# x in five chunks instead of four, with the fp32 tiles as a chunk of their own

**Profile.** The page is one execution under the profiler, slowest core; times in us unless marked ns, Lnnn a source line. Parts: engine busy times, 40 slices in busy tenths (PEclk is TensorE's granted clock), DMA queues, the critical chain, the costliest instruction groups (busy, mean ns, idle before and its releaser), DMA issues.

```text
span 179.3 us, 4045 instructions
## 1 busy us (share of the span) xinstructions
PE 171.0 (95%) x1462; PEld 139.3 (78%) x1462; DVE 144.4 (81%) x307; ACT 118.4 (66%) x205; POOL 19.5 (11%) x32
## 2 busy tenths in 40 slices
PE   7999999999999999999999999999999999999950
PEld 3445463888888888888888888888888888888840
DVE  1798899899996734978969679799593979999783
ACT  2276946799955629399269793890996859737340
POOL 0032300312122100000210000004000000040211
PEclk9999999999999999999999999999999999999997
DMA  5988680799999974800002000000200000003001
GB/s 150 404 192 146 93 177 24 234 213 211 213 215 202 208 128 122 355 0 2 4 0 117 0 0 0 0 0 0 117 0 4 0 4 2 0 0 122 30 29 59
DMA packets 5646, 16.92 MB, mean 94 GB/s; under 512 B 1264, under 2 KB 2048, under 8 KB 5504
## 3 DMA queue, kind: packets, MB, share of 16 engines
q0 software_dynamic: 2304, 8.39, 25.0%
q1 hardware_dynamic: 3328, 8.34, 13.0%
HBM read 23.01 MB, written 2.11 MB: 140 GB/s over the span
## 4 chain that ended last, share of the span: by engine, by line
PE 79%; DVE 12%; DMA 2%; issue 2%; ACT 2%; POOL 1%; POOLq 0%; DVEq 0%
PE gcn L948 15%; PE gcn L950 15%; PE att L964 15%; PE att L958 15%; PE att L960 15%; DVE r_lo L640 3%; DMA x_t<-in_xT 2%; PE att L881 2%; DVE x_parts L526 2%; ACT x_parts L372 1%; DVE peaks_x L537 1%; PE att L851 1%; DVE w_lo L551 1%; POOL top_x L318 1%; DVE x_t L701 1%
## 5 line engine op out<-in xcount | busy, mean ns | idle before, releaser
L958 PE MATMUL att<-r_hi,f_hi 128*128 128x257 f16 x256 | 61.6, 273 | 0.0
L960 PE MATMUL att<-r_lo,f_hi 128*128 128x256 f16 x256 | 61.5, 272 | 0.0
L948 PE MATMUL gcn<-r_hi,adj 128*128 128x258 f16 x256 | 60.0, 273 | 0.0
L950 PE MATMUL gcn<-r_lo,adj 128*128 128x258 f16 x256 | 59.8, 272 | 0.0
L500 DVE SCALAR_TENSOR_TENSOR f<-f,cap,adj 128x512 f32<-128x512 f32 x64 | 45.0, 746 | 18.0 <-ACT f L353 16.5
L964 PE MATMUL att<-r_hi,f_lo 128*128 128x257 f16 x256 | 44.9, 273 | 0.0
L353 ACT ACTIVATE f<-sl_wide,expo_b 128x512 f32<-128x512 f32 (+1 forms) x64 | 42.5, 714 | 0.7 <-DMA sl_wide<-sl_dram 0.7
L509 DVE TENSOR_TENSOR f_lo<-f,f_hi 128x1024 f16<-128x1024 f32 x32 | 39.0, 1220 | 3.5 <-ACT f_hi L360 2.7
L360 ACT CAST f_hi<-f 128x1024 f16<-128x1024 f32 x32 | 33.1, 1036 | 10.3 <-PE att L964 6.0
L964 PEld LDWEIGHTS att<-r_hi,f_lo 128*128 128x128 f16 x256 | 24.9, 97 | 3.5 <-DVE f_lo L509 0.3
L950 PEld LDWEIGHTS gcn<-r_lo,adj 128*128 128x128 f16 (+1 forms) x256 | 25.0, 98 | 3.3
(11 more groups left out here) (119 smaller groups left out, 144.1 us busy)
## 6 DMA issues: line engine op xcount, KB each, us to landing
adj<-in_adjT POOLq DMA_DIRECT2D x16, 512.0 KB, 7.5
x_r<-in_xrows SPq DMA_DIRECT2D x1, 2048.0 KB, 7.8
out_dram<-x_r SPq DMA_DIRECT2D x3, 512.0 KB, 2.7
x_t<-in_xT SPq DMA_DIRECT2D x2, 512.0 KB, 6.1
sl_wide<-sl_dram SPq DMA_DIRECT2D x1, 768.0 KB, 5.1
x_t<-in_xT SPq DMA_DIRECT2D x1, 640.0 KB, 7.7
w_f<-in_w SPq DMA_DIRECT2D x1, 512.0 KB, 4.9
out_dram<-x_r SPq DMA_DIRECT2D x4, 128.0 KB, 1.8
```

What stands on the lines that cost most here:

```text
L948: nc.tensor.matmul(gcn[it][:, 0:GC], a, r_hi[:, jt, G0:RC], start=(jt == 0), stop=False, skip_group_check=True)
L950: return nc.tensor.matmul(gcn[it][:, 0:GC], a, r_lo[:, jt, G0:RC], start=False, stop=(jt == JT - 1), skip_group_check=True)
L958: nc.tensor.matmul(att[it][:, 0:HC], f, r_hi[:, jt, 0:HC], start=(jt == 0), stop=False, skip_group_check=True)
L960: nc.tensor.matmul(att[it][:, 0:D], f, r_lo[:, jt, 0:D], start=False, stop=False, skip_group_check=True)
```

**Starting point.**

- time, median of 3 runs: 181.49 us (181.31 to 181.72)
- the profiled execution: 181.37 us, span 179.3 us
- TensorE matmul busy: 171.0 us, 95% of the span
- VectorE busy: 144.4 us, 81%
- ScalarE busy: 118.4 us, 66%
- GpSimd busy: 19.5 us, 11%
- granted TensorE clock, mean: 0.994
- chain that ended last: TensorE 79%, VectorE 12%, DMA 2%, ScalarE 2%, GpSimd 1%

**Computes.**

```python
attn_a = sigmoid(concat([adj @ x, x], 1) @ Wa.T + ba)
attn_b = sigmoid(concat([adj @ x, x], 1) @ Wb.T + bb)
h = x @ W_sa
s_left, s_right = h @ a_sa[0, :256], h @ a_sa[0, 256:]
e = where(adj != 0, exp(-leaky_relu(s_left[:, None] + s_right[None, :], 0.01)), 0)
x_a = (e / (sum(e, 1, keepdims=True) + 1e-5)) @ h
x_b = adj @ (x @ W_gcnb) + b_gcnb
out = layernorm(x + sigmoid(attn_a * x_a + attn_b * x_b))
```

**Change tried.** x comes in five chunks of 2, 2, 3, 4 and 5 tiles instead of four of 3, 4, 4 and 5. Chunk 0 holds the two fp32 tiles only; its high half is made on ScalarE ahead of that of chunk 3, and its low half on VectorE behind tile 5. Its peak goes over partitions on GpSimd instead of TensorE, and the peaks of chunks 3 and 4 share one GpSimd call. VectorE makes the high half of chunk 1. TensorE has nine warm-up products in a row instead of eight and one.

```diff
@@ -46,15 +46,14 @@
 LEAK = 0.01
 EPS_SUM = 1e-5
 EPS_VAR = 1e-5
-CUT = (0, 3, 7, 11, 16)
+CUT = (0, 2, 4, 7, 11, 16)
 NC = len(CUT) - 1
 RAW = 2
 S6_AFTER = 11
 COLS_AFTER = 8
 EXPO_AFTER = 10
 ROW_AFTER = 12
-WARM = 8
-BRIDGE = 1
+WARM = 9
 LEAD = 8
 TAIL = 7
 GCN_BESIDE = {0: 2, 2: 3}
@@ -230,7 +229,7 @@
         block = ctx.enter_context(nc.Block())
 
         r_banks = [att[0], att[1], gcn[0], gcn[2], gcn[3], att[2], att[3]]
-        sum_x, sum_w = gcn[2][:, 0:1], gcn[3][:, 0:1]
+        sum_w = gcn[3][:, 0:1]
         v_cols = gcn[1][:, 0:2 * KT]
         sl_turn = gcn[1][0:JT, 0:P]
 
@@ -318,10 +317,12 @@
                 nc.gpsimd.partition_all_reduce(top_x[:, c:c + 1], peaks_x[:, c:c + 1], P,
                                                MAXABS).then_inc(top_x_done[c], 1)
 
-            top_of_x(1)
+            for c in range(3):
+                top_of_x(c)
             load_adj(0)
-            top_of_x(2)
-            top_of_x(3)
+            for c in (3, 4):
+                pool.wait_ge(peak_x_done[c], 1)
+            nc.gpsimd.partition_all_reduce(top_x[:, 3:5], peaks_x[:, 3:5], P, MAXABS).then_inc(top_x_done[3], 1)
             load_adj(1)
             pool.wait_ge(peak_6_done, 1)
             nc.gpsimd.partition_all_reduce(top_w[:, 1:2], peaks_w[:, 1:2], P, ADD).then_inc(top_6_done, 1)
@@ -378,20 +379,22 @@
                                      accum_out=peaks_x[:, c:c + 1]).then_inc(peak_x_done[c], 1)
 
             sum_of_x(1)
+            sum_of_x(2)
             act.wait_ge(scale_w_set, 1)
             for k in range(KT):
                 nc.scalar.activation(w_hi[:, k, :], w_f[:, k, :], ACT.Copy,
                                      scale=scale_w[:, 0:1]).then_inc(wh_done, 1)
-            x_high(1)
-            sum_of_x(3)
             x_high(2)
+            sum_of_x(4)
+            x_high(0)
+            x_high(3)
 
             act.wait_ge(r_down_set, 2)
             for t in range(JT):
                 act.wait_ge(r_done, t + 1)
                 nc.scalar.activation(halves(r_hi, t), r_bank(t), ACT.Copy, scale=down(t)).then_inc(rh_done, 1)
                 if t == 1:
-                    x_high(3)
+                    x_high(4)
                     act.wait_ge(v_done, 1)
                     nc.scalar.copy(w6[:, :, 4:6], v_cols.rearrange("p (k c) -> p k c", k=KT)).then_inc(v_copied, 1)
                 if t == ROW_AFTER - 1:
@@ -543,7 +546,7 @@
                 return nc.vector.tensor_scalar(scale, scale, XTOP, XTOP / TINY, ALU.mult, ALU.min)
 
             def scale_of_x(c):
-                dve.wait_ge(top_x_done[c], 1)
+                dve.wait_ge(top_x_done[min(c, 3)], 1)
                 scale_of(scale_x[:, c:c + 1], top_x[:, c:c + 1]).then_inc(scale_x_set[c], 1)
 
             def w_low(k):
@@ -556,33 +559,30 @@
             dve.wait_ge(w_loaded, 16)
             nc.vector.tensor_reduce(peaks_w[:, 0:1], w_f[:], AX.XY, ALU.max,
                                     apply_absolute_value=True).then_inc(peak_w_done, 1)
-            dve.wait_ge(top_x_done[0], 1)
-            nc.vector.reciprocal(scale_x[:, 0:1], sum_x).then_inc(scale_x_set[0], 1)
-            dve.wait_ge(scale_x_set[0], 1)
-            nc.vector.tensor_scalar(x_hi[:, cols(0)], x_t[:, cols(0)], scale_x[:, 0:1], None,
-                                    ALU.mult).then_inc(xh_done[0], 1)
+            scale_of_x(0)
             dve.wait_ge(top_w_done, 1)
             nc.vector.reciprocal(scale_w[:, 0:1], sum_w).then_inc(scale_w_set, 1)
-            nc.vector.tensor_scalar(top_x[:, 0:1], sum_x, XTOP, None, ALU.mult).then_inc(sums_kept, 1)
             nc.vector.tensor_scalar(top_w[:, 0:1], sum_w, XTOP, None, ALU.mult).then_inc(sums_kept, 1)
-            x_low(0)
             scale_of_x(1)
+            dve.wait_ge(scale_x_set[1], 1)
+            nc.vector.tensor_scalar(x_hi[:, cols(1)], x_t[:, cols(1)], scale_x[:, 1:2], None,
+                                    ALU.mult).then_inc(xh_done[1], 1)
+            scale_of_x(2)
             dve.wait_ge(scale_w_set, 1)
             w_low(0)
             w_low(1)
-            peak_of_x(2)
             x_low(1)
-            scale_of_x(2)
-            dve.wait_ge(sums_kept, 2)
-            dve.wait_ge(top_x_done[3], 1)
+            peak_of_x(3)
+            x_low(2)
+            scale_of_x(3)
             link(nc.vector.tensor_reduce(top_x[:, NC:NC + 1], top_x[:, 0:NC], AX.X, ALU.max))
             link(scale_of(scale_x[:, NC:NC + 1], top_x[:, NC:NC + 1]))
             nc.vector.tensor_scalar(r_down[:, 0:NC], top_x[:, 0:NC], scale_x[:, NC:NC + 1], RDOWN / XTOP, ALU.mult,
                                     ALU.mult).then_inc(r_down_set, 1)
             nc.vector.tensor_scalar(r_down[:, NC:NC + 1], scale_w[:, 0:1], scale_x[:, NC:NC + 1], RDOWN, ALU.mult,
                                     ALU.mult).then_inc(r_down_set, 1)
-            x_low(2)
-            scale_of_x(3)
+            x_low(3)
+            scale_of_x(4)
 
             def small_peak():
                 dve.wait_ge(v_loaded, 16 * 3)
@@ -645,7 +645,9 @@
                 if t == 3:
                     small_split()
                 if t == 4:
-                    x_low(3)
+                    x_low(4)
+                if t == 5:
+                    x_low(0)
                 if t == 6:
                     unscale_tiles()
                 if t == COLS_AFTER:
@@ -837,13 +839,8 @@
 
             pe.wait_ge(warm_set, 1)
             pe.wait_ge(ones_set, 2)
-            for total in (sum_x, sum_w):
-                nc.tensor.matmul(total, ones[:], least[:], start=True, stop=False, skip_group_check=True)
+            nc.tensor.matmul(sum_w, ones[:], least[:], start=True, stop=False, skip_group_check=True)
             zeros(WARM)
-            pe.wait_ge(peak_x_done[0], 1)
-            nc.tensor.matmul(sum_x, ones[:], peaks_x[:, 0:1], start=False, stop=True,
-                             skip_group_check=True).then_inc(top_x_done[0], 1)
-            zeros(BRIDGE)
 
             def raw_product(t):
 
@@ -893,23 +890,18 @@
                 return ins
 
 
-            pe.wait_ge(xh_done[0], 1)
-            pe.wait_ge(xl_done, 1)
-            for t in range(RAW, CUT[1]):
-                for i in (0, 2, 1):
-                    ins = x_product(t, i, 1)
-                ins.then_inc(r_done, 1)
-            pe.wait_ge(sums_kept, 2)
-            pe.wait_ge(xh_done[1], 1)
-            for i in range(3):
-                if i == 2:
-                    pe.wait_ge(xl_done, 2)
-                for t in range(CUT[1], CUT[2]):
-                    ins = x_product(t, i)
+            for c in (1, 2):
+                pe.wait_ge(xh_done[c], 1)
+                pe.wait_ge(sums_kept, 1)
+                for i in range(3):
                     if i == 2:
-                        ins.then_inc(r_done, 1)
+                        pe.wait_ge(xl_done, c)
+                    for t in range(CUT[c], CUT[c + 1]):
+                        ins = x_product(t, i)
+                        if i == 2:
+                            ins.then_inc(r_done, 1)
             small_weights()
-            for t in range(CUT[2], JT):
+            for t in range(CUT[3], JT):
                 if t >= len(r_banks):
                     pe.wait_ge(rl_done, t - len(r_banks) + 1)
                 if t in CUT:
@@ -917,7 +909,7 @@
                 x_product(t, 0)
                 x_product(t, 1)
                 if t in CUT:
-                    pe.wait_ge(xl_done, chunk(t) + 1)
+                    pe.wait_ge(xl_done, chunk(t))
                 x_product(t, 2).then_inc(r_done, 1)
                 if t == S6_AFTER:
```

**After the run.** The edit cost 0.58% of the run time.

The kernel after took 182.92 us in the median of eleven runs (181.78 to 183.55), before 181.66 us (181.31 to 182.05): ratio 1.0058 with a 95% interval of 1.0039 to 1.0077, so 0.6% slower and clear of the noise. The profiled execution took 181.88 us with a span of 179.9 us, one of the shortest of the eleven; its trace can show only the part of the loss that all executions share. In five of the eleven the mean granted clock of TensorE was 0.979 to 0.981, and these took 183.07 us and more; in the other six it was 0.988 to 0.996, and their median is 182.35 us.

A forecast was written before the change was run, and what follows sets the result against it. VectorE's chain was taken to set the small columns, hence TensorE's transpose and the end. Small columns 0.8 - 0.45 = 0.35 us later gave 181.8 us, between 181.2 and 182.3; faster 0.22, same 0.38, slower 0.40.

The forecast's parts named there:

- The end moves with the transpose.: Behind the projection stage TensorE runs without a gap, so the end moves with that stage's last wait, the transpose (0.45 us).
- The weights and the raw product come earlier.: At the start, chunk 0 is 128 KB smaller: weights land some 0.3 us earlier, raw product at 5.8 us instead of 6.57.
- So the reciprocal of the weight scale comes 0.75 us earlier.: Early on VectorE's chain: the reciprocal of the weight scale, at 8.61 us before, comes some 0.75 us earlier.
- The first low half comes 0.45 us earlier.: On VectorE's chain, about 0.3 us of the early gain is eaten; the first low half, before at 17.04, comes 0.45 us earlier.
- The late split and the fifth unscale cost 0.8 us ahead of the small columns.: On VectorE ahead of the small columns: chunk 0's low split behind tile 5, about 0.7 us, and a fifth unscale, about 0.1.
- The wait of the small products ends sooner than the transpose's,: On TensorE, the small products also wait for chunk 0's late low split, but this ends before the transpose's wait; no size given.
- The way to the other side: the call for two peaks is not held up and the early chain wins over 1.1 us.: GpSimd's two-peak call runs unhindered, the early chain wins over 1.1 us, more than the late split costs: about 181.1 us; faster 0.22.

**Why the prediction was wrong.**

The forecast was 181.8 us, between 181.2 and 182.3; measured were 182.92 us against 181.66 before, ratio 1.0058 (1.0039 to 1.0077). Slower was the likeliest side of the forecast, by a little (0.40 against 0.38 for the same time), but the size was missed: about 0.3 us of loss were forecast and 1.26 us measured.

The main cause is the low split of chunk 0, moved behind tile 5 on VectorE. It costs in two ways. On VectorE's chain it delays the small columns, and so the transpose and all behind it. And TensorE, which needs this low half for the small products (64 narrow products, of 12 and 6 columns, for the attention columns), stands 0.61 us ahead of them; in 14 of 38 executions the mean granted clock was 0.979 to 0.981, and two traces at such a clock, one of this kernel and one of an edited one with the same wait, show the clock fall to half behind that wait and these products, for about 3 us. With the late split left out the kernel took 181.51 us where before took 181.53 and the unchanged kernel 182.29, all side by side on one chip, and no execution had the low clock. With only the 0.61 us wait filled by products of zeros it took 181.92 us, again without a fall. So there the chain cost 181.92 - 181.51 = 0.41 us and the fall 182.29 - 181.92 = 0.37 us of the median. The second of these is not clear of the noise, as the ratios to before, 1.0023 (1.0009 to 1.0038) and 1.0048 (1.0023 to 1.0073), overlap; it fits that the unchanged kernel's nine executions without the low clock had a median of 182.02 us, close to 181.92.

In the comparison over eleven runs the six executions without a fall had a median of 182.35 us, 0.69 us over before, about the 0.67 us by which the transpose came later. With five others at 183.07 us and more, the median of all eleven became the longest of those six, 182.92 us, an execution at a clock of 0.996 whose length nothing here explains.

Point by point:

- *The end moves with the transpose.* Right where the clock stays up. In all nine traces without a fall, before and the edited kernels among them, the span ends 151.3 to 151.5 us behind the start of the transpose; with a fall behind it, it was 152.4.
- *The weights and the raw product come earlier.* Right: in four traces of the kernel after the weights landed at 5.36 to 5.73 us instead of 6.08, and the raw product started at 5.47 to 5.84 instead of 6.57 (forecast 5.8).
- *So the reciprocal of the weight scale comes 0.75 us earlier.* This step failed. It came 0.36 us earlier, at 8.25, and in three more traces of the same kernel only at 8.49 to 8.52: the program has VectorE wait for the peak of chunk 0 from GpSimd first, and GpSimd's first call began at 7.54 us though its input was there at 4.77. Before, the input of the first call was there only at 8.30 + 0.18 = 8.48 us, and the call began 0.14 us after it, so nothing of this showed.
- *The first low half comes 0.45 us earlier.* Mis-sized: 0.12 us in the first trace (16.92 instead of 17.04), and between 16.84 and 17.40 in the others. From the reciprocal to the first low half the chain grew by 0.24 us, where 0.3 were forecast, so the miss lies in the start. With the sum of chunk 1 put on TensorE the first low half came at 17.11 in the one trace, as TensorE's own start was then later and took GpSimd's place; yet its executions without a fall took 181.65 to 182.05 us, against 182.11 to 182.24 in three of the four without a fall of the unchanged kernel beside it. How much of the lost gain is GpSimd's thus stays open.
- *The late split and the fifth unscale cost 0.8 us ahead of the small columns.* Right: from the first low half to the last step of the small columns the chain took 11.18 us instead of 10.38, and 10.50 and 10.52 with the late split left out. With the early gain of 0.12 us the sum is 0.68, and the transpose came 0.67 us later (forecast 0.35). VectorE's chain isn't quite without idle time, as the prediction had it: it stood 0.4 and 0.2 us for ScalarE in it, but as long before as after. Executions without a fall took 182.35 us in the median of the six in the comparison, just above the range, and 182.14 in that of all 24.
- *The wait of the small products ends sooner than the transpose's,* so I left it out of the sum. It does end sooner, but it isn't free, and leaving it out was the step that put the median well outside the range. Two traces caught what follows it: the granted clock at 0.50, in one from about 27.4 to 30.8 us and in the other from 26.9 to 30.3. In the first, two products of 512 columns take 0.86 us instead of 0.43, and the span is 1.1 us longer than that of the same kernel without the fall. The Trainium skill, page "TensorE: Matmul & The Clock Gate", Part 1, section "What's actually happening", describes a clock gate with two levels, set by how busy TensorE has been; the traces show the two levels, at 0.50 and 1.00.
- *The way to the other side: the call for two peaks is not held up and the early chain wins over 1.1 us.* VectorE's wait behind that call, 0.30 us, was about as long as that for the last peak in its place before, 0.26, but the early chain won 0.12 us.

On GpSimd the Trainium skill, page "GPSIMD Engine Reference", section 2.1, says that the first call to a freshly loaded kernel of that engine pays about 6 us for loading its code, with no instruction in the profile. The traces bear it out in kind: 7.0 to 7.6 us lie between GpSimd's start-up memsets and its first call, ended by nothing that the profile shows. In the kernel before, whose first call had its input only at 8.48 us, nothing of the kind came on top. That this time is a load of code is the page's reading; no run here shows it.

Open stay why the clock fell in some executions and not in others of the same kernel, and six executions of 182.92 to 184.40 us whose mean clock was at 0.988 or more (three of 38 of the unchanged kernel, one each of the kernel with one wait filled, that without the late split and that with the split twice).

**What to carry to other kernels.**

A wait of TensorE that another wait behind it absorbs isn't always free: with 0.6 us ahead of a run of very narrow products the clock went to half in a third of the executions, at 1.1 us each, and with five products of zeros in that wait it did so in none of 12. With the late split left out, waits of 0.42 us ahead of tile 7 and of 0.67 us ahead of the transpose remained, and none of 22 executions had a fall; whether it takes the narrow products was not tested by itself. Look at the clock of every execution, not at one trace, before calling such a wait harmless. Work taken off the head of a chain and put ahead of a later link of the same chain gains only what the head really gives. Here the head waited for GpSimd's first call, which began at 7.46 us or later in every trace after the change.

**What the hardware showed that I had not expected.**

- GpSimd's first call started at 7.46 to 8.06 us in all ten traces after the change, with its input there since 4.7 to 5.1 us.
- The clock fell with TensorE still at work most of the time: TensorE was busy for 1.38 of the 2 us from 24 to 26 us and without a gap in the next, and the clock stood at half from about 27.4 us. The same stretch with the same busy time fell in one run and not in another.
